# Four attention stages of a transformer stack: own PSUM banks for scores, bias in place, new order

## What was changed

L0_attn keeps its code and gets a new table PLACES. L3_attn gets a new table and `in_place=True`. L0_xattn and L1_xattn call a new function `wide_mha`, with a new table each and `by_dve=(3,)`. Lines of it that differ from `mha`:

```diff
@@ PLACES, two of four tables @@
     "causal": (9.2, {
-            "QK": 0.4, "V": 2.8, "S0": 3.6, "bias0": 4.3, "max0": 8.3, "sub0": 9.3, "exp0": 9.9, "T0": 13.6,
-            "S1": 7.5, "bias1": 11.2, "max1": 11.5, "sub1": 13.5, "exp1": 15.2, "T1": 14.4, "T0c": 16.0,
...
-            "y": 23.9, "sq": 26.7, "var": 30.3, "ln": 31.4, "close": 31.9, "vz": 7.0}),
+            "QK": -2.8, "V": -2.2, "S0": -1.1, "S1": 3.1, "T0": 9.5, "T1": 11.2, "ZO": 17.0, "y": 20.3,
+            "var": 24.2, "bias0": 5.8, "max0": 6.6, "sub0": 6.9, "bias1": 8.0, "max1": 8.6, "sub1": 14.5,
+            "norm": 24.0, "close": 32.5, "kc": -1.5, "qc": -1.4, "vc": -0.4, "exp0": 9.0, "exp1": 13.6,
...
-    "masked": (8.9, {
+    "masked": (7.6, {
+            "KV": -5.7, "Q": -2.0, "S": -1.1, "T0": 5.0, "T1": 5.2, "T2": 9.1, "T3": 9.2, "ZO": 11.6,
+            "y": 13.7, "var": 17.0, "qc": 0.5, "max0": 1.3, "sub0": 4.5, "max1": 5.5, "sub1": 7.3, "T3c": 9.5,
...
@@ wide_mha: scores in banks 0 to 3, one set; banks 4 and 5 in turn for KV, Q, T0 to T3 @@
+        all_scores = ps[:, 0:4, :]
+        emptied = {"KV": [k_ready, vt_ready], "Q": [q_ready], **{f"T{g}": [pt_ready[g]] for g in range(G)}}
...
+            return ps[:, 4 + turn_of[use, t] % 2, :]
...
+            def scores(t):
+                u = t % 2
+                pe.wait_ge(q_ready, t + 1)
+                pe.wait_ge(kbd_ready, t + 1)
+                if t >= 1:
+                    pe.wait_ge(sub_ready[1], t)
+                for bp in range(NB // 2):
+                    for b2 in range(2):
+                        b = 2 * bp + b2
+                        for g in range(G):
+                            m = pe.matmul(ps[64 * b2:64 * b2 + 64, g, bp * 256:bp * 256 + 256],
+                                          Qt[u][32 * g:32 * g + 32, b * S:(b + 1) * S],
+                                          Kbd[u][32 * g:32 * g + 32, b, :, :], start=True, stop=True)
+                m.then_inc(s_mm, 1)
+
+            def transposes(g):
...
+                    for j in range(4):
...
@@ the copy of a quarter of the transposes: g = 3 by VectorE, 0 to 2 by ScalarE @@
+                if g in by_dve:
+                    eng.tensor_copy(PT[t % 2][:, g, :], bank(f"T{g}", t)).then_inc(pt_ready[g], 1)
+                else:
+                    eng.activation(PT[t % 2][:, g, :], bank(f"T{g}", t), ACT.Copy).then_inc(pt_ready[g], 1)
@@ program @@
-            mha(nc, k, "L0_xattn", True, "qkvo",
+            wide_mha(nc, k, "L0_xattn", True, "qkvo",
...
-                DH ** -0.5, PLACES["relative"], has_wo=False, bias=d["L3_attn_bias"], early=relative, ahead=(joint,))
+                DH ** -0.5, PLACES["relative"], has_wo=False, bias=d["L3_attn_bias"], early=relative, ahead=(joint,), in_place=True)
```

More of the change, by code:

```diff
@@ L179 @@
     "causal": (9.2, {
[4 rows of a table removed]
-    "plain": (8.9, {
[4 rows of a table removed]
-    "masked": (8.9, {
[4 rows of a table removed]
[4 rows of a table added]
+    "plain": (7.6, {
[5 rows of a table added]
+    "masked": (7.6, {
[4 rows of a table added]
     "relative": (9.2, {
[4 rows of a table removed]
[4 rows of a table added]
 }
@@ L3423, in program @@
                 arriving=(x_loaded, rest_loaded, d), ahead=(plain, quantised, linear, masked), in_place=True)
-            mha(nc, k, "L0_xattn", True, "qkvo",
+            wide_mha(nc, k, "L0_xattn", True, "qkvo",
                 c(bq="L0_xattn_bq", bk="L0_xattn_bk", bv="L0_xattn_bv", bo="L0_xattn_bo"),
-                DH ** -0.5, PLACES["plain"], early=plain)
+                DH ** -0.5, PLACES["plain"], early=plain, by_dve=(3,))
             quantised_ffn(nc, k, quantised)
             linear_attention(nc, k, linear, col)
-            mha(nc, k, "L1_xattn", True, "qkvf",
+            wide_mha(nc, k, "L1_xattn", True, "qkvf",
                 c(bq="L1_xattn_bq", bk="L1_xattn_bk", bv="L1_xattn_bv", bo="L1_xattn_bf"),
-                DH ** -0.5, PLACES["masked"], add_q=True, rowmask=True, centred=False, early=masked, ahead=(gated,))
+                DH ** -0.5, PLACES["masked"], add_q=True, rowmask=True, centred=False, early=masked, ahead=(gated,), by_dve=(3,))
             routed_experts(nc, k, d, "L1_ffn", gated)
```

331 lines of the change are left out of this document (added), and 25 rows, old and new, of the table PLACES.

## What the kernel has to compute

```python
q, k, v = heads(x @ Wq + bq), heads(src @ Wk + bk), heads(src @ Wv + bv)   # src: x or ctx_1024
scores = einsum('bhid,bhjd->bhij', q, k) / sqrt(8)
attn = softmax(scores + bias, axis=-1)
out = einsum('bhij,bhjd->bhid', attn, v).reshape(B, L, 128) @ Wo + bo
x = layernorm(x + out)
```

## Where the time went without the edit

| what | value |
|---|---|
| runs | 4883.20, 4884.61, 4886.26 us; median 4884.61 |
| profiled execution: span from first to last instruction | 4883.3 us; no other time is given for it |
| busy: TensorE, VectorE, ScalarE, GpSimd | 92%, 71%, 63%, 31% of the span |
| granted TensorE clock, mean | 0.966 |
| the four stages: start of first to start of last K spread | 13.3 to 296.8, 325.2 to 592.5, 1110.9 to 1384.7, 3653.0 to 3926.3 us |

### Profiler output for the unedited kernel

How to read it: one execution, slowest core, us unless ns; L and a number is a source line. 1 busy time by engine, 2 the same in 40 slices (tenths; PEclk the granted TensorE clock), 3 DMA queues, 4 the chain that set the end, 5 groups by cost and what they waited for, 6 DMA issues and landing times. The chain is left out here.

```text
span 4883.3 us, 101364 instructions
## 1 busy us (share of the span) xinstructions
PE 4474.0 (92%) x37631; PEld 2945.7 (60%) x37631; DVE 3454.5 (71%) x5379; ACT 3091.3 (63%) x5451; POOL 1518.6 (31%) x1948
## 2 busy tenths in 40 slices
PE   8999978899978997999999999779979989999888
PEld 6767646566767774444444444566657767777565
DVE  7877767567865335889999995663349966666747
ACT  5766667575664335888888888663347854444356
POOL 3434434213415770000000000037735622222327
PEclk9999989899989998999999999899999999999999
DMA  2000000000011113000000000411130000000110
GB/s 104 2 2 2 2 1 1 1 1 14 2 60 38 52 52 114 1 0 1 1 1 0 1 1 1 121 34 52 53 105 2 2 2 2 1 2 1 56 55 36
DMA packets 124457, 119.54 MB, mean 24 GB/s; under 512 B 19536, under 2 KB 104528, under 8 KB 123216
## 3 DMA queue, kind: packets, MB, share of 16 engines
q1 hardware_dynamic: 106576, 77.38, 5.1%
q0 software_dynamic: 17408, 35.69, 2.5%
HBM read 82.60 MB, written 30.41 MB: 23 GB/s over the span
## 5 line engine op out<-in xcount | busy, mean ns | idle before, releaser
L2279 POOL TENSOR_TENSOR L_xattn_E<-L_xattn_E,L_xattn_rz 128x256 f32<-128x256 f32 x16 | 10.2, 636 | 1273.1 <-DVE L_xattn_rz L2435 1273.1
L1355 POOL DMA_INDIRECT L_ffn_xg<-L_ffn_xrows,L_ffn_take x272 | 263.2, 968 | 281.2 <-DVE L_ffn_take L1650 198.9
L1419 PEld LDWEIGHTS L_ffn_ps<-L_ffn_early_down,L_ffn_mT 128*128 128x128 f32 x1904 | 246.6, 191 | 106.1 <-issue 79.8
L1361 POOL DMA_INDIRECT L_ffn_yrows<-L_ffn_yo,L_ffn_put x272 | 268.4, 987 | 98.1 <-issue 55.8
L1399 PE MATMUL L_ffn_ps<-L_ffn_up,L_ffn_xT 128*128 x544 | 258.7, 557 | 18.9 <-issue 7.8
L2515 POOL TENSOR_TENSOR L_xattn_E<-L_xattn_E,L_xattn_rz 128x1024 f32<-128x1024 f32 x64 | 123.7, 1933 | 470.5 <-DVE L_xattn_rz L2735 470.5
L1419 PE MATMUL L_ffn_ps<-L_ffn_early_down,L_ffn_mT 128*128 x1904 | 259.1, 276 | 2.4 <-DVE L_ffn_yo L1680 1.3
L1843 PE MATMUL L_attn_ps<-L_attn_mix,L_attn_wck 128*128 128x512 f32 x512 | 240.6, 592 | 0.0
L1859 PE MATMUL L_attn_ps<-L_attn_rl,L_attn_wcv 128*128 128x512 f32 x512 | 240.6, 592 | 0.0
L1509 ACT ACTIVATE L_ffn_mT<-L_ffn_ps 128x512 f32<-128x512 f32 x136 | 81.2, 597 | 235.7 <-PE L_ffn_ps L1408 235.6
L1669 DVE TENSOR_TENSOR L_ffn_m<-L_ffn_b,L_ffn_ps 128x512 f32<-128x512 f32 x136 | 93.5, 688 | 186.7 <-PE L_ffn_ps L1399 186.7
(11 more groups left out here) (618 smaller groups left out, 13402.1 us busy)
## 6 DMA issues: line engine op xcount, KB each, us to landing
L_ffn_row_hot<-L_ffn_yrows SPq DMA_DIRECT2D x32, 256.0 KB, 2.9
L_ffn_col_hot<-L_ffn_yrows SPq DMA_DIRECT2D x32, 256.0 KB, 3.3
L_ffn_w<-in_L_ffn_e_W SPq DMA_DIRECT2D x32, 256.0 KB, 4.5
L_ffn_xrows<-L_ffn_xtok SPq DMA_DIRECT2D x42, 192.0 KB, 2.1
L_ffn_xg<-L_ffn_xrows,L_ffn_take POOLq DMA_INDIRECT x272, 2.5
L_ffn_yrows<-L_ffn_yo,L_ffn_put POOLq DMA_INDIRECT x272, 2.3
main_x<-in_xT SPq DMA_DIRECT2D x8, 512.0 KB, 7.3
main_ctx<-in_ctxT SPq DMA_DIRECT2D x4, 1024.0 KB, 11.6
```

The source lines that it names most:

```text
L1355: pool.indirect_dma_start(xg[t % RING][:], None, xrows, bass.IndirectOffsetOnAxis(ap=take[:, t:t + 1], axis=0)) \
L1361: pool.indirect_dma_start(yrows, bass.IndirectOffsetOnAxis(ap=put[:, t:t + 1], axis=0), yo[t % RING][:], None).then_inc(scattered[t % RING ...
L1419: g = pe.matmul(ps[1][:, 3, 0:P], mT[u][0:rows[a], a * P:(a + 1) * P], down[a][:, bass.ds(at, P)], start=(a == 0), stop=(a == FT - 1))
```

## Forecast, written ahead of the run

TensorE's own sequence was taken to bound L0_xattn, L1_xattn and steady L0_attn, VectorE to bound L3_attn. 16 + 24.5 + 14 + 13 + 1 = 68.5 us off the 4883.3 span gives 4814.8; forecast 4816, range 4788 to 4846.

## Measured

| | before | after |
|---|---|---|
| median of the runs | 4883.9 us (4880.25 to 4886.26, 4 runs) | 4821.91 us (4819.33 to 4823.44, 4 runs) |
| profiled span, mean granted clock | 4883.3 us, 0.966 | 4819.6 us, 0.962 |
| L0_attn, first to last spread of K | 283.5 us | 273.8 us |
| L0_xattn | 267.3 us | 240.0 us |
| L1_xattn | 273.8 us | 260.7 us |

The account below looks back on a forecast made before the run.

Parts of the forecast that it names:

- Score blocks: L0_xattn and L1_xattn: 32 passes, eight tiles side by side, take 1.02 us; one of two blocks saved, 1.02 us per tile.
- L0_xattn: Cross-attention stage: tile falls from 8.62 to 7.83 us, 0.79 less, 24.5 us over 31 tiles.
- L1_xattn: Cross-attention stage: tile falls from 8.83 to 8.33 us, 0.50 less, 16 us over 31 tiles.
- The chain through the reciprocal: L1_xattn: outputs, ScalarE's reciprocal, normalise, second subtraction, Q copy, next score block; the longest chain, setting 8.33 us per tile.
- reciprocal chain is covered: Rival, cross-attention stages: quick hand-offs or earlier reciprocal leave TensorE's or VectorE's loop, 7.6 and 7.7; 4791 us; chance 0.15.
- L3_attn: Bias in PSUM instead of SBUF gives VectorE back 0.41 to 0.45 us per tile; 8.82 to 8.37, 14 us.
- 0 if the slow subtraction has another cause: L3_attn: low end of the 14 us gain, no gain if SBUF operands are not what slows the subtraction.
- L0_attn: Order alone: 12 us from removing the tie and 1 for steadier alternation, 13 us; ends 0 and 16.
- The tie: L0_attn: equal places at 4.3 in the old order, settled differently by rounding, make TensorE wait; removal booked at 12 us.
- the rival's stumbling order: Rival, L0_attn: tie not the cause, or new order stumbles elsewhere at start; 13 us back, 4829; chance 0.15.
- Ends: Ends of stages: drain about as long as before, 1 us taken off.
- The clock rival: Rival, cross-attention stages: TensorE's pauses lower the granted clock, 112 us, kernel 4928 us; chance 0.03.

Follow-up runs that it names:

- The run with y late: Changed kernel with L1_xattn's table moved: output projection and what follows one tile later, query projection and its copy earlier; 4807.11 us, ratio 0.9844.
- the version with both: Changed kernel with the later output projections of L0_xattn and L1_xattn together; 4797.86 us, ratio 0.9827.
- the run above: Kernel before with in_place=True in L3_attn (bias in PSUM) and its old order; 4906.72 us, ratio 1.0053.
- The order alone: Changed kernel without in_place in L3_attn: new order, biased scores in SBUF as before; 4819.24 us, ratio 0.9874.
- the tie alone: Kernel before with two numbers of L0_attn's table moved (bias0 4.3 to 4.5, close 31.9 to 32.0); 4871.43 us, ratio 0.9976.
- L0_xattn with y late: Changed kernel with L0_xattn's output projection and all that follows it one tile later; 4807.42 us, ratio 0.9845.

## Looking back

### Why the prediction came out right

**Score blocks.** Right in mechanism: 1.05 us for 32 passes where I took 1.02. The Trainium skill (TensorEngine Tiling (Array Packing), Tiling Modes) has different tiles execute in parallel, and this trace agrees up to eight (32 passes in 1.05 us, 16 in 1.02). The estimate from the Trainium skill's 3.07 (TensorE: Matmul & The Clock Gate, Part 3), 0.3 us more per block, is not borne out.

**L0_xattn.** 24.5 forecast, 27.3 measured. The steady tile is 7.83, to the hundredth, and that hundredth is luck: from one score block (430.53) to the next, y starts 0.11 us later than walked (7.31 for 7.20), and the scores follow it after 0.52 where I had 0.63. The difference in the stage is the first three tiles, 20.6 us where steady ones would take 23.5, which I had priced at nothing.

**L1_xattn.** 16 forecast, 13.1 measured. The chain through the reciprocal is there, but the tile is 8.37 where I had 8.33 (the outputs end 0.10 us later than walked, and the last wait before TensorE takes 0.05 and not 0.14), and the second and third gap are 10.27 and 9.13, within and just behind the 14.9 us at the lower clock. I had not walked the second chain, through ScalarE's copy of T0 to the query projection on TensorE. The run with y late removes both, and its tile of 7.86, with TensorE busy 99% of the time, shows one more term that was short: TensorE's own sum is near 7.8, not the 7.6 that I added up. The rival "reciprocal chain is covered" (4791) is what the version with both comes near to, by another order and not by quick hand-offs.

**L3_attn.** 14 forecast, 11.8 measured, and the step is half wrong in its cause. "Both subtractions read SBUF today" was to be why they are slow, and the bias in PSUM the cure. SBUF inputs are needed for it: with the scores in PSUM the subtraction stays short beside the spread (1.21 in the run above, and 1.22 to 1.23 in L0_attn before, where 27 of them start while the spread runs). But they are not enough, and the missing half is the meeting with GpSimd's spread. The mean of 1.448 that I compared with 1.225 is one of two kinds, 1.22 and 1.67, and I took it for one kind without looking at when the spread starts. The size was right, some 0.45 us of VectorE a tile; the cure was already in the new order. The order alone gives 10.1 of the 11.8 in this stage and all of the change's total (4819.24 against 4821.91, no difference); the bias in PSUM in the old order costs 24. The bound of "0 if the slow subtraction has another cause" was wrong too: the cause was in part another, and the gain came all the same.

**L0_attn.** 13 forecast, 9.7 measured. The tie is the cause (12 us by two numbers). What is missing is the stand of 2.02 us with the low clock behind it in this one execution, and not the rival's stumbling order: six others of the same code give the stage 268.2 to 271.4 us, 12 to 15 less than 283.5, about what was forecast.

**Ends** gave 63.7 - 61.9 = 1.8, for the 1 booked, as a sum of larger parts. From the last spread of L0_attn to the first of L0_xattn it was 28.4 us and is 24.9; the stretches behind the other three stages, other layers included, give 2.2, -3.0 and -0.6, and the start -0.3. The first falls with the tie alone too (26.3). So "about as long" holds in sum only.

The errors, +2.8, -2.9, -2.2, -3.3 and +0.8, sum to -4.8: close to the forecast partly because they go both ways, and one of them belongs to one execution. The clock rival did not come: 1.00 in the even stretches of all four stages, despite pauses of 0.3 to 0.4 us on TensorE in each tile. What the clock took was at the starts of stages and behind that one stand in L0_attn, which no term of the sum named.

### What to carry to other kernels

Before a slow instruction is put down to its operands, see whether its mean hides two kinds, and look in the timelines at what the other engines do during its slow and its fast instances: a new order may be the whole cure. A stage's time out of one execution can hold a stand that the next one lacks; look at the same stage in other runs before an order is blamed. Where a table of numbers sets the order, look at outliers of the gap between tiles for ties: here two numbers were worth as much as a rebuilt stage. And when a block on the bounding engine becomes shorter, walk the tile again on every engine that feeds it, since the bound moves to hand-offs, and an operation put later (y here) can bring it back.

### What the runs showed of the hardware

- Eight tiles of 32x64 run side by side: 32 passes in 1.05 us, where 16 passes on four tiles take 1.02.
- Passes on different array tiles don't all start in order of issue, by inference from the starts: with groups 2 and 3 issued after 0 and 1, the block still took 1.08 us, and eight passes started within some 0.07 us. Only waiting for completion made it 2.21.
- A subtraction with two SBUF inputs on VectorE and a multiply on GpSimd delay each other: whichever starts later grows by the overlap less some 0.14 us (1.22 to 1.67 or 2.37, and 1.89 to 2.81). With the input in PSUM (1.21 beside 1.89), and for a maximum with one SBUF input (1.21), nothing of the kind is seen.
- At and behind idle stretches of TensorE of 2.63 and 2.02 us the granted clock was at the lower level for 6.8 and 6.9 us, and the gap between tiles there was 5.3 and 5.6 us longer than the steady one. It is not so each time: behind one of 1.47 us (L0_xattn with y late), and behind a second wait of 2.63 us in L0_attn in the run with the bias in PSUM, the clock stayed at the upper level.
- TensorE stood 2.02 us within a block of output matmuls with nothing in the trace to wait for. It is open why; in other executions of the same code it stood 1.47, 0.88 or less than 0.8.
